# Dividing the q product around the last product with v, in steps on units of two, three and four key blocks

### What is the reference?

```python
xn = _layernorm(x, axis=-1)
x = x + attn(xn, ...) + ffn(xn, ...)
# attn:
q = (hidden_states @ Wq.T).reshape(bsz, q_len, N_HEADS, HEAD_DIM).transpose(0, 2, 1, 3)
q = q * cos + _rotate_half(q) * sin
...
scores = jnp.einsum('bhqd,bhkd->bhqk', q, k) * scale
scores = jnp.where(causal[None, None], scores, jnp.asarray(-1000000000.0, dt))
attn = jax.nn.softmax(scores, axis=-1)
out = jnp.einsum('bhqk,bhkd->bhqd', attn, v)
out = out.transpose(0, 2, 1, 3).reshape(bsz, q_len, N_HEADS * HEAD_DIM)
return out @ Wo.T
```

### Which lines change?

In a step whose transposes and products with v are of a unit with two, three or four key blocks, the q product becomes two parts: QF, the first six matmuls (k = 0 and 1), just ahead of the last product with v, and Q, the other six, at the end of the step as before. The waits of the q product stand ahead of QF. The calendar is told of the two parts, each with half of the cost, so the orders of the other engines are drawn up anew.

```diff
--- before.py
+++ after.py
@@ -130,6 +130,8 @@
                 if kind == "W":
                     at = min(at, first_pv + 0.4)
                 step.append((at, 2 if at >= len(tiles) else 0, order, (kind, n, j)))
+                if kind == "Q" and blocks in (2, 3, 4):
+                    step.append((len(tiles) - 0.6, 0, order, ("QF", n, j)))
         step = [e[-1] for e in sorted(step, key=lambda e: (e[0], e[1], e[2] if len(e) > 3 else 0))]
         if k == 0:
             step = OPENING
@@ -166,7 +168,7 @@
 
 
 def product_needs(kind, n, j, tiles):
-    if kind == "Q":
+    if kind in ("QF", "Q"):
         return [("dve", "Q", n - 1, 0)] if n >= AHEAD else []
     if kind == "W":
         return [("dve", "PV", n, key_blocks(n) - 1)]
@@ -178,10 +180,19 @@
     return [("dve", "T", n, j)] + ([("dve", "W", n - 1, 0)] if j == 0 and n else [])
 
 
+def q_part(kind, n):
+
+    divided = n >= AHEAD + EARLY and key_blocks(n - AHEAD - 1) in (2, 3, 4)
+    return (0, KC // 2) if kind == "QF" else (KC // 2 if divided else 0, KC)
+
+
 def product_cost(kind, n, j):
     if kind == "S":
         return max(3 * key_blocks(n) * P * 0.00045, 0.33)
-    return {"Q": 2.72, "T": 0.44, "PV": 0.72, "W": 2.72}[kind]
+    if kind in ("QF", "Q"):
+        part = q_part(kind, n)
+        return (part[1] - part[0]) * 0.68
+    return {"T": 0.44, "PV": 0.72, "W": 2.72}[kind]
 
 
 def orders():
@@ -1077,25 +1088,27 @@
         def heads_tensor(pe):
             for kind, n, j in PRODUCTS:
                 e, i = unit_kv(n), unit_block(n)
-                if kind == "Q":
+                if kind in ("QF", "Q"):
                     x = n // AHEAD % 2
-                    if n % BATCH in (0, AHEAD):
-                        pe.wait_ge(x_ready[x], (n // BATCH + 1) * 16)
-                    w_q = wq[:, n % 2]
-                    if n in (2, 3):
-                        w_q = opening_wq[:, n - 2]
-                        pe.wait_ge(opening_loaded, 64)
-                    else:
-                        pe.wait_ge(wq_loaded[n % 2], n // 2 * 16 + 16)
-                    if n >= AHEAD:
-                        pe.wait_ge(q_read, n if n >= AHEAD + EARLY else n - AHEAD + 1)
+                    part = q_part(kind, n)
+                    w_q = opening_wq[:, n - 2] if n in (2, 3) else wq[:, n % 2]
+                    if part[0] == 0:
+                        if n % BATCH in (0, AHEAD):
+                            pe.wait_ge(x_ready[x], (n // BATCH + 1) * 16)
+                        if n in (2, 3):
+                            pe.wait_ge(opening_loaded, 64)
+                        else:
+                            pe.wait_ge(wq_loaded[n % 2], n // 2 * 16 + 16)
+                        if n >= AHEAD:
+                            pe.wait_ge(q_read, n if n >= AHEAD + EARLY else n - AHEAD + 1)
                     bank = query_bank(n)
-                    for k in range(KC):
+                    for k in range(*part):
                         for m, (w, p) in enumerate(PASSES):
                             mm = nc.tensor.matmul(bank[:], w_q[:, w, k], x2T[:, x, p, k],
                                                   start=(k == 0 and m == 0),
                                                   stop=(k == KC - 1 and m == len(PASSES) - 1))
-                    mm.then_inc(q_done, 1)
+                    if kind == "Q":
+                        mm.then_inc(q_done, 1)
                 elif kind == "S":
                     hd, W = n * GRP + j, key_blocks(n) * P
                     if j == 0 and n % TB == 0:
```

### Where does the old version spend its time?

How to read it: one execution, slowest core, us unless ns; L and a number is a source line. 1 busy time by engine, 2 the same in 40 slices (tenths; PEclk the granted TensorE clock), 3 DMA queues, 4 the chain that set the end, 5 groups by cost and what they waited for, 6 DMA issues and landing times.

```text
span 2369.2 us, 33501 instructions
## 1 busy us (share of the span) xinstructions
PE 2320.2 (98%) x11776; PEld 1957.9 (83%) x11776; DVE 1484.6 (63%) x3630; ACT 1132.6 (48%) x2219; POOL 949.7 (40%) x803
## 2 busy tenths in 40 slices
PE   7999999998999999999999999999999999999998
PEld 6888888876888888888888888888888888888877
DVE  5453444435666676767676667667666767676765
ACT  3534535254444454545454445445444545454544
POOL 3010010103545454545454554545454545454543
PEclk9999999999999999999999999999999999999999
DMA  6766767787131313131312243221313131313010
GB/s 241 263 242 208 283 225 273 266 317 274 36 107 38 113 37 107 36 116 41 111 46 98 81 160 100 97 98 46 107 42 111 37 107 36 116 41 111 28 54 19
DMA packets 107814, 288.43 MB, mean 122 GB/s; under 512 B 8832, under 2 KB 41600, under 8 KB 96640
## 3 DMA queue, kind: packets, MB, share of 16 engines
q1 hardware_dynamic: 105536, 282.10, 34.9%
q10 hardware_dynamic: 2112, 4.19, 0.5%
HBM read 202.38 MB, written 83.89 MB: 121 GB/s over the span
## 4 chain that ended last, share of the span: by engine, by line
PE 83%; DMA 5%; DVE 4%; issue 3%; ACT 3%; POOL 1%; DVEq 0%; POOLq 0%; ACTq 0%; SPq 0%
PE ob L1140 16%; PE scores L1114 16%; PE qb L1095 14%; PE ob L1155 13%; PE ptb L1126 10%; PE ring L864 6%; PE ring L881 4%; DMA ff_raw<-in_ffw 4%; PE down L890 2%; PE ring L916 2%; DVE pT L1056 1%; ACT ff_w L650 1%; ACT pT L1013 1%; ACT long_prob L998 0%; DVE q_sin L1051 0%
## 5 line engine op out<-in xcount | busy, mean ns | idle before, releaser
L1013 ACT ACTIVATE pT<-ptb 128x512 fp32r<-128x512 f32 x576 | 335.0, 594 | 506.7 <-PE ptb L1126 504.2
L1140 PE MATMUL ob<-pT,v_sb 128*128 128x512 f32 x1728 | 476.4, 405 | 7.0 <-DVE pT L1056 7.0
L1056 DVE TENSOR_TENSOR pT<-ptb,pT 128x512 fp32r<-128x512 f32 x576 | 390.8, 688 | 96.3 <-ACT pT L1013 92.7
L984 POOL TENSOR_TENSOR q_cos<-q_cos,q_sin 128x512 f32<-128x512 f32 x125 | 161.7, 1294 | 543.8 <-DVE q_cos L1052 543.8
L978 POOL TENSOR_TENSOR long_prob<-long_prob,rinv 128x384 f32<-128x384 f32 (+3 forms) x256 | 304.3, 1201 | 172.1 <-DVE rinv L1074 172.1
L1095 PE MATMUL qb<-xT,wq 128*128 128x512 f32 x1488 | 358.2, 389 | 0.0
L978 POOL TENSOR_TENSOR short_prob<-short_prob,rinv 128x512 f32<-128x512 f32 (+3 forms) x256 | 278.2, 1094 | 189.5 <-DVE rinv L1074 186.7
L1140 PEld LDWEIGHTS ob<-pT,v_sb 128*128 128x128 f32 x1728 | 304.2, 188 | 59.5 <-DVE pT L1056 13.6
L1114 PE MATMUL scores<-kT,late_qT 128*128 128x384 f32 (+3 forms) x1536 | 343.6, 359 | 0.0
L1095 PEld LDWEIGHTS qb<-xT,wq 128*128 128x128 f32 x1488 | 279.3, 188 | 59.5
L998 ACT ACTIVATE long_prob<-long_prob,nmax 128x384 f32<-128x384 f32 (+3 forms) x256 | 205.3, 802 | 171.7 <-DVE nmax L1035 169.1
(11 more groups left out here) (98 smaller groups left out, 2988.2 us busy)
## 6 DMA issues: line engine op xcount, KB each, us to landing
wq<-w_parts SPq DMA_DIRECT2D x126, 512.0 KB, 3.8
w_parts<-stage SPq DMA_DIRECT2D x32, 1024.0 KB, 5.0
ff_raw<-in_ffw SPq DMA_DIRECT2D x56, 384.0 KB, 3.9
k_parts<-stage SPq DMA_DIRECT2D x128, 128.0 KB, 2.5
v_parts<-stage SPq DMA_DIRECT2D x32, 512.0 KB, 3.6
w_raw<-in_wqo SPq DMA_DIRECT2D x32, 512.0 KB, 6.0
kT<-k_parts SPq DMA_DIRECT2D x32, 512.0 KB, 6.0
v_sb<-v_parts SPq DMA_DIRECT2D x16, 1024.0 KB, 8.3
```

Of the source, the lines that this page charges most:

```text
L984: nc.gpsimd.tensor_tensor(qc, qc, qs, ALU.add).then_inc(q_turned, 1)
L1013: nc.scalar.activation(pT[:, t % 4, HI], ptb[t % 2][:], ACT.Copy).then_inc(pT_hi, 1)
L1056: nc.vector.tensor_tensor(pT[:, t % 4, LO], ptb[t % 2][:], pT[:, t % 4, HI].bitcast(F32), ALU.subtract).then_inc(pT_split, 1)
L1140: mm = nc.tensor.matmul(ob[:], v_sb[e % 2][:, x, j], pT[:, t % 4, y], start=(j == 0 and (x, y) == (HI, HI)), stop=(is_last(kind, n, j) and ...
```

### How long did it take before?

| | |
|---|---|
| time, median of 3 runs | 2371.19 us (2368.8 to 2373.54) |
| the profiled execution's own time | 2370.99 us |
| its span in the profile | 2369.2 us |
| TensorE (PE) busy | 2320.2 us, 98% |
| VectorE (DVE) busy | 1484.6 us, 63% |
| ScalarE (ACT) busy | 1132.6 us, 48% |
| GpSimd (POOL) busy | 949.7 us, 40% |
| granted TensorE clock | 0.998 of full speed |
| chain that ended last | PE 83%, DMA 5%, DVE 4%, issue 3%, ACT 3% |

### What did the forecast say?

TensorE was taken to bound the kernel, losing only short waits for VectorE. Covering 16 waits gives 7 to 9.6 us, taken as 8.5, with nothing from three- and four-block steps: 2371.2 - 8.5 = 2362.7 us, range 2358 to 2367.5.

### Faster or slower?

Run time stayed within half a per cent, down by 0.46%.

The changed kernel takes 2361.02 us (median of 4 runs, 2357.95 to 2362.1) where the kernel before takes 2370.26 us (median of its 4 runs beside them). The ratio is 0.9954, with a 95% interval of 0.994 to 0.9968: faster by 0.46%, 10.9 us by the ratio and 9.2 us by the medians. The profiled execution took 2361.81 us, its span 2360.0 us (2369.2 before). The range given, 2358 to 2367.5 us, holds the time.

The account below looks back on a forecast made before the run.

Parts of the forecast that it names:

- The wait and its owner: Before a product with v in two-block steps: TensorE waits 16 times, 7.0 us in all, until VectorE has split pT.
- Its size: Two-block steps: 16 waits of 0.44 to 0.60 us, covered by six q matmuls of 1.37 us, save 7 to 9.6 us.
- nothing to gain in three-block steps: Steps of three and four blocks: the last product with v doesn't wait, so nothing is gained.
- No new wait for oT: Before the output product: 3.42 - 1.37 = 2.05 us are left for oT's split, which needs 1.52.
- The way to slower: One kind of step: VectorE's q passes precede oT's split, 2.3 us too late; about 2398 us; chance of slower 0.06.

### Why was the prediction right, and where one step of it missed?

The change made the kernel faster by 0.46% (ratio 0.9954, 0.994 to 0.9968; 2361.0 us measured), and the main cause is the one forecast: 16 times, once in each group, TensorE stood before the last product with v of the unit of two key blocks until VectorE had split the last tile of pT (the transposed probabilities), and six q matmuls that were ready now fill that time. This gives 10.5 of the 12.4 us by which the steps of the attention part became shorter. The other 1.9 us lie where the forecast had none. A step below is named by the key blocks of the unit whose products with v it holds.

- **The wait and its owner.** The forecast took the 16 waits of the product with v for VectorE from the list of waits. Two-block steps went from 9.70 to 9.04 us, and the 16 waits are gone. With the q product divided in these steps alone the kernel took 2360.7 us, the same gain. With VectorE's last split done twice, the kernel before took 9.0 us more (2380.4 us, ratio 1.0038) and its 16 waits grew from 7.0 to 16.5 us, while the changed kernel with the same extra pass took 2360.2 us and kept its 9.04 us steps. That shows the split as what was waited for, and the q matmuls as what covers it.
- **Its size.** The gap between two records is 0.44 us; from start to start, against the same three score matmuls elsewhere, the forecast read 0.60 us, and gave 7 to 9.6 us for 16. The step became 0.66 us shorter, 10.5 us for 16, above the 9.6 that bounded this term. Starts were the better ruler, and what was still missing is that the three matmuls right behind the wait took 0.80 us, and 0.69 now, of which six q matmuls at 1.42 us instead of 1.37 give 0.05 back (0.60 + 0.11 - 0.05). The Trainium skill ("Perfetto Trace Analysis", "Summary: the profiler window per engine type") says that the end of a TensorE record is an estimate; the trace agrees, with a gap of 0.44 us in the records where the step lost 0.66.
- **The step that missed: nothing to gain in three-block steps.** The forecast held that the last product with v doesn't wait there. It does: the weight loads wait 0.28 us for the split of pT, and 0.13 us of that reached the step (10.44 to 10.31 us, 1.9 us in all). The product takes 0.80 us from its start to the next one's there, and 0.68 in the changed kernel. With the division in three- and four-block steps alone, the three-block steps took 10.31 us and the two-block steps kept 9.72. The matmul records show no gap there, since their ends are modelled; the weight-load queue shows it, with 32 waits of 13.6 us in all where the matmuls have 16 of 7.0 us. That this wait is the cause is read from the traces; no run lengthened the split in these steps. In four-block steps nothing is gained, as forecast (12.65 and 12.64 us).
- **No new wait for oT** (the sum of the products with v, copied and split, which the output product reads). The forecast left 2.05 us for a copy and split that take 1.52. In the changed kernel the split ends 0.51 us ahead of the output product in the three-block step, where 0.53 was forecast, and 0.72 us in the two-block step.
- **The way to slower** that was named, VectorE's passes over q ahead of the split of oT, didn't come: the order lists of the other engines are unchanged. It is real, though. With the whole q product put ahead of the last product with v in two-block steps, the lists do change and the passes come first, the output product waits 1.23 us for oT, and the kernel takes 2381.7 us (ratio 1.0038, 1.0023 to 1.0053). The place of the product and the order changed together in that run. Going by its trace, the order alone is worth an estimated 0.7 us a step, 11 us in all, so moving the whole product in the old order would at best have come out even.
- **The sum.** 8.5 us were forecast (2362.7 us). The steps give 10.5 + 1.9 = 12.4 us, the ratio 10.9 and the two spans 9.2. Of the 3.2 us between the steps and the spans, 2.6 are in two stretches where TensorE's granted clock was lower in the profiled execution: 1.0 us at the opening of the attention part (0.66 against 0.80 before, 580 to 595 us) and 1.6 us in the last unit (0.92 against 1.00). Another 0.4 us is the first part, which ran that much longer. So two terms were too small, the two-block steps by 2.0 us (10.5 for 8.5) and the three-block steps by 1.9. That the total came within 2 us of the forecast is in part luck: in the profiled execution, other stretches that ran longer hide 3.2 of these 3.9 us.

How much q is carried ahead matters little once it is as long as the wait: with three matmuls (0.75 us) instead of six (1.42 us) the two-block step took 9.07 us and the kernel, in one run, 2359.7.

The q matmuls were ready all along in the kernel before, yet TensorE stood, because they came later in its program. The Trainium skill ("TensorE: Matmul & The Clock Gate", "Step-by-step: what each phase is for") says that matmuls stay in program order and only weight loads are pulled ahead. The trace agrees for the matmuls: before, all twelve follow the waiting product at 1392.17. Which product stands in front of a wait is for the program's order to settle.

### What carries over to other kernels?

On an engine that is 98% busy, look for a wait that comes back once per group, and for work that is ready and stands behind it in the program: carry ahead a part about as long as the wait (0.75 us for 0.60 here), and leave the rest where it is, so that what follows the waiting product keeps its time; the whole product ahead, with the orders of the other engines that came with it, turned a gain of 11 us into a loss of 9. Before the move, reckon how long the next reader of the delayed result needs (1.52 us) against what is left to it (2.05 us). Where an order is made by a calendar, look at what it draws up for the moved work. Read TensorE's waits in the weight-load queue too, and size them from start to start of equal pieces, as gaps between matmul records show too little or nothing.

### What did the runs show of the hardware?

- Twelve matmuls of 128x512 take 2.72 to 2.75 us from their first start to the next product's, 227 to 229 ns each, although each record says 389 ns: records overlap, and "busy" sums hide short waits.
- Breaking an accumulation in one PSUM bank by three matmuls into another costs nothing that can be seen: six, three and six matmuls took 1.42, 0.69 and 1.35 us, 3.46 together. At 229 ns each the fifteen would take 3.44.
- Behind the same 4.8 us wait of TensorE the granted clock of the stretch from 580 to 595 us differed from run to run: 0.80 before, 0.66 after, 0.90 with three- and four-block steps divided. Such dips shift single times by 1 to 3 us, the size of a side effect here, while the median lengths of the later steps that an edit doesn't touch agree from run to run within 0.03 us. For a change worth 0.13 us a step, the step lengths decide and the total doesn't.
